# Linear attention: the output bias as a three-row bf16 product instead of a one-row f32 product

## The chip, the cores and the metric

One core of a Trainium2 chip runs the whole program in one launch. The metric is the device time of an execution in microseconds; for the kernel before it is the median of three runs, 836.19 us (835.83 to 836.57). Engines are named as in the profile: PE (TensorE, products), PEld (its loads of the stationary operand), DVE (VectorE), ACT (ScalarE), POOL (GpSimd), SP (the queue that issues most transfers).

## The reference

The input is 16 images of 128 channels and 16 x 16 positions, 4096 tokens of width 128. Five layers follow each other: a channel and position gate, an attention with biases, a windowed attention with a 16-expert layer of which two are chosen per token, a causal linear attention, and an 8-expert layer of which one is chosen. Only the linear attention matters here:

```
q = relu(x Wq) + eps;  k = relu(x Wk) + eps;  v = x Wv          (8 heads of 16)
out[n] = (sum_{m<=n} (q[n].k[m]) v[m]) / (sum_{m<=n} q[n].k[m])
y = out Wo + bo                                                  (128 wide)
```

y is added to the tokens, and the next layer's gate, a product of the normalised tokens with 8 columns, decides each token's expert.

## The kernel before, in words

The program is a row of stages; the one that the diff touches is `attend_linear`. It works image by image, 256 tokens each, 16 images, in slots `s` (`SLOTS` runs from -6 to 44), two slots to an image: `n = s // 2`, even and odd. Every engine's instructions are written out by hand in the order of the slots, and each engine runs its own list in that order; waits on semaphores tie the lists together. In one pass over a pair of slots PE does

- in each slot the scores of half the heads (L1301) and, one slot later, the weighting of the values with the masked scores (L1317);
- in an even slot the projection to q and k (L1275), a turn of the normalised heads (L1340), a turn of the incoming rows (L1264) and, every fourth slot from 12 on, a count of tokens per expert in bf16 (L1367, L1370, L1374);
- in an odd slot the output projection (L1354, L1355) of the image two before, the value projection (L1288) of the image after, and a turn of the heads (L1329).

ACT copies the scores out of the accumulators (L1407), makes keys (L1413), and copies turned tiles (L1420, L1425, L1433). POOL masks the scores to the causal half (L1239), computes reciprocal roots for the normalisation (L1223 and L1226 for rows that come in, L1231 and L1234 for rows that go out) and, from slot 13 on, scatters one tile of 128 rows a slot to its experts (L1217). DVE takes values (L1489, L1494), adds the output to logits and tokens (L1520, L1524), normalises heads (L1502, L1508) and rows (L1469), measures rows (L1454, L1458), makes q and k positive (L1479), and from slot 10 on chooses experts (L1538 to L1546) and places tokens (L1552 to L1558). At the end SP fills the experts' last rows (L1193) before the last stage begins.

The output projection makes 136 columns for each half image: 128 of the output and 8 of the gate, whose weights are folded into Wo. The bias is one row `out_bias` of 136 f32 numbers, put together by POOL at the stage's start (L1201, L1202). It is added on PE: a product of a one-row stationary of ones with that row opens the accumulation, and the product with the weights closes it:

```python
if n == 0:
    pe.wait_ge(bias_placed, 1)
for a in range(2):
    nc.tensor.matmul(out_part(a), consts["ones"][0:1, :], out_bias[:], start=True, stop=False)
    mm = nc.tensor.matmul(out_part(a), normedT[:, a, :], w["o"][:], start=False, stop=True)
```

An f32 product stands in the trace as two records of each kind, so L1354 has 64 for 16 images and two halves; a turn has one.

Of the kernel before, what the change touches and what calls it, by code (L numbers as in the profile page):

```python
# [6 lines left out]
BF16 = mybir.dt.bfloat16  # L7
INT32 = mybir.dt.int32
UINT32 = mybir.dt.uint32
ALU = mybir.AluOpType  # L10
# [3 lines left out]
C = 128  # L14
# [1056 lines left out]
def attend_linear(nc, xf, tokens, rows, slots, load_experts, w, consts, parity, o_bias, bias_gated, gate_bias, logits, top,  # L1071
# [11 lines left out]
    ident = consts["ident"]  # L1083
# [4 lines left out]
    GATED = C + E3  # L1088
    LATER = 13

    with stage(nc, "linear") as (sb, sem):
# [15 lines left out]
        roots_in = sb("roots_in", [128, 4, 2, 2])  # L1107
        rstd_in, std_in = roots_in[:, :, 0, :], roots_in[:, :, 1, :]
        power = sb("power", [128, 2, 2])
        out_bias = sb("out_bias", [1, GATED])  # L1110
        few = [128, TOGETHER, E3]
        before16 = sb("before16", [128, 128], BF16)
        ones16 = sb("ones16", [128, 128], BF16)
# [44 lines left out]
        rstd_ready = sem("rstd_ready")  # L1158
        rows_ready = sem("rows_ready")
        bias_placed = sem("bias_placed")  # L1160
        values_gated = sem("values_gated")
        logits_ready = sem("logits_ready")
        blank_set = sem("blank_set")
        counts_cast = sem("counts_cast")
# [10 lines left out]
        def runs(n):  # L1175
            return 0 <= n < IMAGES

        def out_part(a):

            return ps[:, TURN, 0:GATED] if a else ps[:, MISC, 2 * GATED:3 * GATED]  # L1180
# [3 lines left out]
        with nc.Block() as block:  # L1184
# [12 lines left out]
            @block.gpsimd  # L1197
            def _(pool):
                nc.gpsimd.memset(power[:, 0], -0.5)
                nc.gpsimd.memset(power[:, 1], 0.5).then_inc(zeros_set, 1)  # L1200
                nc.gpsimd.tensor_copy(out_bias[:, 0:C], o_bias[0:1, :])  # L1201
                nc.gpsimd.tensor_copy(out_bias[:, C:], bias_gated[0:1, :]).then_inc(bias_placed, 1)  # L1202
                nc.gpsimd.memset(vaug[:], 0.0).then_inc(zeros_set, 1)
                pool.wait_ge(zeros_set, 2)
                nc.gpsimd.memset(vaug[:, :, :, :, :, 16:17], 1.0).then_inc(zeros_set, 1)
                nc.gpsimd.memset(blank[:, 0:C], 0.0).then_inc(blank_set, 1)
                nc.gpsimd.memset(blank[:, C:C + 1], 1.0).then_inc(blank_set, 1)
                nc.gpsimd.tensor_copy(before16[:], consts["before"][:])
                nc.gpsimd.tensor_copy(ones16[:], consts["ones"][:]).then_inc(counts_cast, 1)
                signals.clear(pool)  # L1210

                def scatter(t):
                    pool.wait_ge(position_ready, t // TOGETHER + 1)
                    if t == 0:
                        pool.wait_ge(numbered, 1)
                    pool.wait_ge(rows_ready, t // 2 + 1)
                    nc.gpsimd.indirect_dma_start(  # L1217
                        out=slots[:, :], out_offset=bass.IndirectOffsetOnAxis(ap=position[:, t:t + 1], axis=0),
                        in_=rows[:, t, :], in_offset=None, bounds_check=BLANK_ROW - 1).then_inc(scattered, 16)

                def roots(n):
                    pool.wait_ge(spread_in_ready, n + 1)
                    nc.gpsimd.tensor_scalar(raised_in[:, n % 2], spread_in[:, n % 2, :, 1], LN_EPS, None, ALU.add)\  # L1223
                        .then_inc(eps_in_added, 1)
                    pool.wait_ge(eps_in_added, n + 1)
                    nc.gpsimd.tensor_tensor(roots_in[:, n % 4], raised_in[:, n % 2, None, :].to_broadcast([128, 2, 2]),  # L1226
                                            power[:], ALU.pow).then_inc(rstd_in_ready, 1)

                def root(n, from_, above, out, measured, added, done):
                    pool.wait_ge(measured, n + 1)  # L1230
                    nc.gpsimd.tensor_scalar(above[:, n % 2], from_[:, n % 2, :, 1], LN_EPS, None, ALU.add)\  # L1231
                        .then_inc(added, 1)
                    pool.wait_ge(added, n + 1)
                    nc.gpsimd.tensor_tensor(out[:, n % 4], above[:, n % 2], power[:, 0], ALU.pow).then_inc(done, 1)  # L1234

                def keep_causal(s):
                    pool.wait_ge(prob_ready, s + 1)
                    causal = prob[:, s % 2].rearrange("p r (b n) -> p (r b) n", b=2)[:, :, 0:128]
                    nc.gpsimd.affine_select(out=causal, in_=causal, pattern=[[0, 8], [1, 128]], base=0,  # L1239
                                            channel_multiplier=-1, compare_op=ALU.is_ge, fill=0.0)\  # L1240
                        .then_inc(masked, 1)

                for s in SLOTS:
                    n, odd = s // 2, s % 2
                    if 0 <= s < 2 * IMAGES:
                        keep_causal(s)
                    if not odd and runs(n + 3):
                        roots(n + 3)
                    if odd and runs(n - 3):
                        root(n - 3, spread, raised, rstd, spread_ready, eps_added, rstd_ready)  # L1250
                    if 0 <= s - LATER < TILES:
                        scatter(s - LATER)

            @block.tensor
            def _(pe):
# [87 lines left out]
                def project_out(n):  # L1343
                    pe.wait_ge(normedT_ready, n + 1)
                    pe.wait_ge(in_ready, min(n + 5, IMAGES))
                    pe.wait_ge(vaug_ready, min(n + 3, IMAGES))
                    if n >= 4:
                        pe.wait_ge(counts_read, (n - 4) // 2 + 1)
                    if n >= 1:
                        pe.wait_ge(tokens_ready, n)  # L1350
                    if n == 0:
                        pe.wait_ge(bias_placed, 1)
                    for a in range(2):
                        nc.tensor.matmul(out_part(a), consts["ones"][0:1, :], out_bias[:], start=True, stop=False)  # L1354
                        mm = nc.tensor.matmul(out_part(a), normedT[:, a, :], w["o"][:], start=False, stop=True)  # L1355
                    mm.then_inc(out_projected, 1)

# [93 lines left out]
            def _(dve):  # L1451
# [75 lines left out]
                link = link_on(dve, chained)  # L1527
# [21 lines left out]
                def place_tokens(g):  # L1549
# [8 lines left out]
                    nc.vector.tensor_copy(position[:, TOGETHER * g:TOGETHER * (g + 1)], place[:])\  # L1558
                        .then_inc(position_ready, 1)

                def list_tiles():
                    total, padded, end, jump = (ends[:, i, :] for i in range(4))
                    final = base[:, GROUPS, :]
                    nc.vector.tensor_copy(fill_row[:], final).then_inc(fills_known, 1)
                    link(nc.vector.tensor_tensor(total, final, base[:, 0, :], ALU.subtract))
                    link(nc.vector.tensor_scalar(ends_int[:], total, 127.0, None, ALU.add))
                    link(nc.vector.tensor_single_scalar(ends_int[:], ends_int[:], 7, ALU.arith_shift_right))
                    link(nc.vector.tensor_copy(padded, ends_int[:]))
                    link(nc.vector.tensor_tensor_scan(end, consts["ones"][:, 0:E3], padded, 0.0, ALU.mult, ALU.add))
                    link(nc.vector.tensor_scalar(jump, padded, -128.0, float(REGION), ALU.mult, ALU.add))  # L1570
                    shape = [128, S3, E3]
                    link(nc.vector.tensor_tensor(past[:], end[:, None, :].to_broadcast(shape),
                                                 consts["tile"][:, 0:S3, None].to_broadcast(shape), ALU.is_le))
                    link(nc.vector.tensor_tensor(jumps[:], past[:], jump[:, None, :].to_broadcast(shape), ALU.mult))
                    expert_at, jumped, row_at = (tile_at[:, i, :] for i in range(3))
                    link(nc.vector.tensor_reduce(out=expert_at, in_=past[:], axis=AX.X, op=ALU.add))
                    link(nc.vector.tensor_reduce(out=jumped, in_=jumps[:], axis=AX.X, op=ALU.add))
                    link(nc.vector.scalar_tensor_tensor(out=row_at, in0=consts["tile"][:, 0:S3], scalar=128.0,
                                                        in1=jumped, op0=ALU.mult, op1=ALU.add))
                    link(nc.vector.tensor_scalar(tile_expert[:], expert_at, float(E3 - 1), None, ALU.min))  # L1580
                    link(nc.vector.tensor_scalar(tile_row[:], row_at, float(BLANK_ROW), None, ALU.min))
# [4 lines left out]
                for s in SLOTS:  # L1586
                    n, odd = s // 2, s % 2
                    g = s // 4 - 3
                    if s % 4 == 1 and 0 <= g < GROUPS:
                        place_tokens(g)  # L1590
                    if s % 4 in (2, 3) and 0 <= g + 1 < GROUPS:
# [890 lines left out]
```

## Time and profile before

| | |
|---|---|
| median of three runs | 836.19 us |
| the profiled execution, its own time | 835.66 us |
| its span in the trace | 833.9 us |
| mean granted clock of PE in it | 0.916 |
| busy over the whole span | PE 683.3, PEld 511.7, DVE 603.5, ACT 408.9, POOL 428.3 us |
| the linear stage | from 577.95 to 732.5 us |
| first and last L1354 | 604.1 and 713.5 us |

Times in the rows are microseconds from the span's start. A row of the timeline has the start, the length, the engine, the line, the operation, what it writes and reads, how many were merged, and in brackets how long the engine was idle ahead of it and what ended that. PE's products overlap, so the distance from start to start says more than a length. Shares over the whole span mix five stages with different limits, so the stage is read by itself.

### The profile page before, as it was taken

Reading aid. Unit: us, or ns where it says so; the run is one execution under the profiler, and the core shown is the slowest. Engines: PE = TensorE matmul, PEld = TensorE weight load, DVE = VectorE, ACT = ScalarE, POOL = GpSimd, SP = SyncE. Lnnn points to the kernel's source line nnn. Section 1 sums busy time; section 2 is a strip of 40 time slices with the busy share of each in tenths; the row PEclk is TensorE's granted clock in tenths of the full one; section 3 lists DMA queues with packets and bytes.
Section 4 is the critical chain, followed back from the end, with each engine's and each line's share of the span. In section 5 each row is a group of like instructions: output and inputs, shape, how many; then the busy total and the mean of one; then the engine's idle time right before and its main releaser. Section 6 shows DMA issues by size and latency. Waiting matters only on the chain. (4 is left out here: it accounts for less than half of the span.)

```text
span 833.9 us, 20896 instructions
## 1 busy us (share of the span) xinstructions
PE 683.3 (82%) x7055; PEld 511.7 (61%) x7057; DVE 603.5 (72%) x1723; ACT 408.9 (49%) x795; POOL 428.3 (51%) x570
## 2 busy tenths in 40 slices
PE   1688899999999999898556898773999999269994
PEld 0254556666666656555356787761677776169992
DVE  4764578887877878886797888767567775557764
ACT  1543556655664544444273666530666665044432
POOL 0436013333338878888306777701556887615551
PEclk9979999999999999999566999986999999579995
DMA  7910000000000000000001222412600000122216
GB/s 212 328 45 1 3 2 2 3 3 2 3 2 4 3 15 15 17 22 21 26 1 39 55 52 55 47 9 67 165 2 8 18 21 25 58 59 69 67 44 202
DMA packets 42316, 37.38 MB, mean 45 GB/s; under 512 B 8947, under 2 KB 34536, under 8 KB 42212
## 3 DMA queue, kind: packets, MB, share of 16 engines
q1 hardware_dynamic: 35300, 24.55, 10.4%
q0 software_dynamic: 4800, 9.40, 4.9%
q10 hardware_dynamic: 2112, 2.10, 0.8%
q8 instruction: 59, 0.97, 0.5%
q14 instruction: 45, 0.37, 0.1%
HBM read 26.76 MB, written 9.46 MB: 43 GB/s over the span
## 5 line engine op out<-in xcount | busy, mean ns | idle before, releaser
L954 DVE TENSOR_REDUCE attend_negmax<-ps 128x4 f32<-128x1024 f32 (+1 forms) x128 | 139.5, 1090 | 75.0 <-PE ps L752 74.6
L889 ACT ACTIVATE attend_prob<-ps 128x1024 f32<-128x1024 f32 (+1 forms) x128 | 110.9, 866 | 138.6 <-PE ps L762 138.6
L752 PE MATMUL ps<-attend_key,attend_query 32*128 32x256 f32 (+2 forms) x1024 | 124.8, 360 | 13.2 <-DVE attend_negmax L954 12.1
L762 PE MATMUL ps<-attend_query,attend_key 32*128 32x256 f32 (+2 forms) x1024 | 125.3, 360 | 1.6 <-ACT attend_prob L889 1.6
L752 PEld LDWEIGHTS ps<-attend_key,attend_query 32*128 32x128 f32 x1024 | 79.6, 184 | 53.9 <-issue 46.0
L1895 POOL DMA_INDIRECT sums_xs<-table,sums_source x79 | 77.2, 977 | 52.6 <-DVE sums_source L1829 28.8
L762 PEld LDWEIGHTS ps<-attend_query,attend_key 32*128 32x128 f32 x1024 | 88.6, 185 | 3.0 <-issue 2.9
L1655 PE MATMUL ps<-sums_xT,sums_own 128*128 128x128 f32 x632 | 84.0, 280 | 0.0
L1655 PEld LDWEIGHTS ps<-sums_xT,sums_own 128*128 128x128 f32 x632 | 78.4, 195 | 0.0
L678 POOL TENSOR_SCALAR attend_raised<-attend_spread 128x2 f32<-128x2 f32 x32 | 7.5, 235 | 122.6 <-DVE attend_spread L1014 122.5
L1955 ACT ACTIVATE sums_hidden<-ps 128x512 f32<-128x512 f32 x79 | 47.2, 598 | 34.0 <-PE ps L1655 33.3
L2126 POOL DMA_INDIRECT outputs<-expert_y,expert_token x39 | 37.9, 972 | 50.0 <-DVE expert_y L2232 48.0
L804 PE MATMUL ps<-attend_prob,attend_vaug 128*32 128x256 f32 (+2 forms) x1024 | 59.6, 351 | 1.9 <-POOL attend_prob L672 1.9
L1407 ACT ACTIVATE linear_prob<-ps 128x1536 f32<-128x1536 f32 x32 | 46.1, 1442 | 27.7 <-PE ps L1301 27.7
L1965 DVE TENSOR_REDUCE partial<-sums_hidden 128x4 f32<-128x512 f32 x79 | 53.8, 681 | 4.6 <-ACT sums_hidden L1955 2.0
L668 POOL TENSOR_SCALAR_AFFINE_SELECT attend_prob<-attend_prob 128x512 f32<-128x512 f32 x64 | 44.9, 701 | 20.1 <-ACT attend_prob L889 20.1
L1239 POOL TENSOR_SCALAR_AFFINE_SELECT linear_prob<-linear_prob 128x1024 f32<-128x1024 f32 x32 | 35.2, 1101 | 26.4 <-ACT linear_prob L1407 26.2
L1644 DVE COPY sums_own<-w1T 128x512 f32 x79 | 35.3, 447 | 17.0 <-PE ps L1655 11.8
L698 POOL TENSOR_SCALAR rows<-tokens,attend_spread,attend_rstd 128x128 f32<-128x128 f32 x56 | 45.1, 814 | 1.3
L2217 ACT ACTIVATE expert_hidden<-expert_before 128x512 f32<-128x512 f32 x39 | 24.6, 630 | 42.0 <-DVE expert_before L2258 42.0
L672 POOL TENSOR_SCALAR_AFFINE_SELECT attend_prob<-attend_prob 128x512 f32<-128x512 f32 x64 | 40.9, 639 | 4.4
L1655 PE MATMUL ps<-expert_xT,expert_own 128*128 128x128 f32 x312 | 42.9, 282 | 0.0
(368 smaller groups left out, 1586.7 us busy)
## 6 DMA issues: line engine op xcount, KB each, us to landing
attend_query<-attend_negmaxT SPq DMA_DIRECT2D x512, 0.5 KB
w<-in_L_ffn_w SPq DMA_DIRECT2D x1, 4096.0 KB, 27.9
expert_xs<-slots SPq DMA_DIRECT2D x39, 64.5 KB, 1.9
x<-in_x ACTq DMA_DIRECT2D x4, 512.0 KB, 7.3
table<-rows SPq DMA_DIRECT2D x16, 128.0 KB
experts<-in_L_ffn_W SPq DMA_DIRECT2D x1, 2048.0 KB, 8.4
experts<-in_L_ffn_W SPq DMA_DIRECT2D x4, 512.0 KB, 9.5
rows<-outputs SPq DMA_DIRECT2D x8, 256.0 KB, 4.9
```

The source lines that it names most:

```text
L668: nc.gpsimd.affine_select(out=causal, in_=causal, pattern=[[0, 2], [0, 2], [1, 128]], base=0, channel_multiplier=-1, compare_op=ALU.is_ge, ...
L698: last = nc.gpsimd.tensor_scalar(rows[:, t, 0:C], tokens[:, t, :], spread[:, n % 2, a, 0:1], rstd[:, n, a:a + 1], ALU.subtract, ALU.mult)
L752: return nc.tensor.matmul(ps[:, SCORE + i, at:at + width], query[rows, n % 3, odd, a * 128:(a + 1) * 128], key[rows, n % 3, odd, from_:fro ...
L762: return nc.tensor.matmul(ps[:, KEY_SCORE + i, at:at + width], key[rows, n % 3, odd, b * 128:(b + 1) * 128], query[rows, n % 3, odd, from_ ...
L804: mm = nc.tensor.matmul(ps[32 * r:32 * r + 32, HEADS, c:c + width], vaug[:, n % 3, b, g, r, :], of_pair(n, 2 * g + r // 2)[:, r % 2, at:at ...
L889: nc.scalar.activation(of_pair(t // 4, t % 4)[:, :, 0:wide], ps[:, KEY_SCORE:KEY_SCORE + 2, 0:wide], ACT.Exp).then_inc(prob_ready, 1)
L954: last = nc.vector.tensor_reduce(out=negmax[:, s % 2, 0:4].rearrange("p (a r) -> p r a", a=2), in_=ps[:, SCORE:SCORE + 2, 0:2 * width].rea ...
L1407: nc.scalar.activation(prob[:, s % 2, :, 0:384], ps[:, SCORE:SCORE + 4, 0:384], ACT.Copy).then_inc(prob_ready, 1)
L1655: mm = nc.tensor.matmul(ps[:, bank + r % 2, c * 128:(c + 1) * 128], own[:, r % ring, c * 128:(c + 1) * 128], xT[:, r % 4, :], start=True, ...
L1895: nc.gpsimd.indirect_dma_start(out=xs[:, s % RING, :], out_offset=None, in_=table[:, :], in_offset=bass.IndirectOffsetOnAxis(ap=source[:, ...
L1955: nc.scalar.activation(hidden[:, r % 2, :], ps[:, UP + r % 2, :], ACT.Silu).then_inc(hidden_ready, 1)
L1965: nc.vector.tensor_reduce(out=partial[:, bass.ds(s, 1), :].rearrange("p s c -> p (s c)"), in_=hidden[:, r % 2, :].rearrange("p (c n) -> p ...
```

## The change

`out_bias` gets three equal rows. Once, at the head of slot 1 of its list, DVE splits the bias into three bf16 pieces: it rounds the f32 row to bf16, subtracts that from the row, rounds what is left, and so on; in each step the piece is multiplied with a column of the identity that keeps one of the three rows, and the three are added to one tile `bias_pieces` of 3 x 136 bf16. The three pieces have the f32 number as their sum. On PE a stationary of three rows of bf16 ones (`ones16`, which existed for the counts) times `bias_pieces` opens the accumulation. The product with the weights stays f32.

```diff
-        out_bias = sb("out_bias", [1, GATED])
+        out_bias = sb("out_bias", [3, GATED])
+        bias_left = sb("bias_left", [3, GATED])
+        bias_piece = sb("bias_piece", [3, GATED], BF16)
+        bias_pieces = sb("bias_pieces", [3, GATED], BF16)
...
-                nc.gpsimd.tensor_copy(out_bias[:, 0:C], o_bias[0:1, :])
-                nc.gpsimd.tensor_copy(out_bias[:, C:], bias_gated[0:1, :]).then_inc(bias_placed, 1)
+                nc.gpsimd.tensor_copy(out_bias[:, 0:C], o_bias[0:3, :])
+                nc.gpsimd.tensor_copy(out_bias[:, C:], bias_gated[0:3, :]).then_inc(bias_placed, 1)
...
                     if n == 0:
-                        pe.wait_ge(bias_placed, 1)
+                        pe.wait_ge(bias_split, 1)
+                        pe.wait_ge(counts_cast, 1)
                     for a in range(2):
-                        nc.tensor.matmul(out_part(a), consts["ones"][0:1, :], out_bias[:], start=True, stop=False)
+                        nc.tensor.matmul(out_part(a), ones16[0:3, :], bias_pieces[:], start=True, stop=False)
...
+                def split_bias():
+
+                    dve.wait_ge(bias_placed, 1)
+                    for i in range(3):
+                        from_ = out_bias if i == 0 else bias_left
+                        link(nc.vector.tensor_copy(bias_piece[:], from_[:]))
+                        if i < 2:
+                            link(nc.vector.tensor_tensor(bias_left[:], from_[:], bias_piece[:], ALU.subtract))
+                        mask = consts["ident"][0:3, i:i + 1]
+                        if i == 0:
+                            link(nc.vector.tensor_scalar(bias_pieces[:], bias_piece[:], mask, None, ALU.mult))
+                        else:
+                            last = nc.vector.scalar_tensor_tensor(out=bias_pieces[:], in0=bias_piece[:], scalar=mask,
+                                                                  in1=bias_pieces[:], op0=ALU.mult, op1=ALU.add)
+                            if i == 1:
+                                link(last)
+                    last.then_inc(bias_split, 1)
...
+                    if s == 1:
+                        split_bias()
```

`link` lets the next DVE instruction wait for the one it wraps.

On DVE, between q and k made positive in slot 0 and the row normalisation that opens slot 1, the kernel before has:

```order
L1458 BN_AGGR linear_spread_in<-linear_stats_in 128x2 x2
L1479 TENSOR_SCALAR linear_full<-ps 128x512
L1469 TENSOR_SCALAR rows<-tokens,linear_spread_in,linear_roots_in 128x128 x2
L1489 TENSOR_TENSOR logits<-ps,linear_roots_in 128x16
L1494 COPY linear_vaug<-ps 128x8x16 x2
```

and the changed one (its lines are 5 further down here):

```order
L1484 TENSOR_SCALAR linear_full<-ps 128x512
L1571 CAST linear_bias_piece<-linear_out_bias 3x136
L1573 TENSOR_TENSOR linear_bias_left<-linear_out_bias,linear_bias_piece 3x136
L1576 TENSOR_SCALAR linear_bias_pieces<-linear_bias_piece,const_all 3x136
L1571 CAST linear_bias_piece<-linear_bias_left 3x136
L1573 TENSOR_TENSOR linear_bias_left<-linear_bias_left,linear_bias_piece 3x136
L1578 SCALAR_TENSOR_TENSOR linear_bias_pieces<-linear_bias_piece,const_all,linear_bias_pieces 3x136
L1571 CAST linear_bias_piece<-linear_bias_left 3x136
L1578 SCALAR_TENSOR_TENSOR linear_bias_pieces<-linear_bias_piece,const_all,linear_bias_pieces 3x136
L1474 TENSOR_SCALAR rows<-tokens,linear_spread_in,linear_roots_in 128x128 x2
L1494 TENSOR_TENSOR logits<-ps,linear_roots_in 128x16
```

Eight instructions come in between; the others keep their order. On PE the first output projection of the changed kernel, in slot 5, reads

```order
L1321 MATMUL ps<-linear_prob,linear_vaug 32x128 x4
L1359 MATMUL ps<-linear_bias_pieces,linear_ones 128x136
L1360 MATMUL ps<-wo,linear_normedT 128x136
L1359 MATMUL ps<-linear_bias_pieces,linear_ones 128x136
L1360 MATMUL ps<-wo,linear_normedT 128x136
L1292 MATMUL ps<-wv,xf 128x136 x2
```

where before L1354 stood with `linear_out_bias` and `const_all` as operands; nothing on PE is moved.

## Rows read from the trace of the kernel before

**Rows 1.** Windows: length; busy PE, PEld, DVE, ACT, POOL (count); PE clock; DMA.

```profile
650.00:660.00 10.00, 10.00 (x111) 7.61 (x113) 7.29 (x38) 6.26 (x8) 8.26 (x11) 1.00 0.07 21
660.00:670.00 10.00, 9.68 (x131) 7.31 (x124) 7.39 (x38) 6.23 (x8) 9.12 (x12) 1.00 0.05 16
710.00:720.00 10.00, 4.20 (x26) 2.71 (x26) 7.19 (x39) 0.38 (x1) 6.81 (x10) 0.53 0.11 34
```

**Rows 2.** Timeline of PE: start, length, line; image 8's output projection.

```profile
664.32 0.86 PE L1317 MATMUL ps<-linear_prob,linear_vaug 128*32 128x256 f32 x16 [0.17 <-POOL linear_prob L1239]
665.11 0.49 PE L1354 MATMUL ps<-linear_out_bias,const_all 1*128 1x136 f32 x2
665.53 0.50 PE L1355 MATMUL ps<-wo,linear_normedT 128*128 128x136 f32 x2
665.96 0.49 PE L1354 MATMUL ps<-linear_out_bias,const_all 1*128 1x136 f32 x2
...
667.18 0.60 PE L1329 MATMUL ps<-const_all,linear_heads 128*128 128x128 f32 x4
```

**Rows 3.** Timeline of PE: the first bias product of images 0 and 1.

```profile
604.14 0.49 PE L1354 MATMUL ps<-linear_out_bias,const_all 1*128 1x136 f32 x2
...
611.55 0.49 PE L1354 MATMUL ps<-linear_out_bias,const_all 1*128 1x136 f32 x2
```

**Rows 4.** Timeline of all engines, 650 to 668: the loop of two images.

```profile
651.90 0.17 DVE L1489 TENSOR_TENSOR logits<-ps,linear_roots_in 128x16 f32<-128x16 f32 x1 [1.19 <-PE ps L1288]
...
657.09 1.09 ACT L1413 ACTIVATE linear_key<-linear_full,query_scale 128x256 f32<-128x256 f32 x2 [0.90 <-DVE linear_full L1479]
658.09 1.43 ACT L1407 ACTIVATE linear_prob<-ps 128x1536 f32<-128x1536 f32 x1
...
659.60 1.09 POOL L1239 TENSOR_SCALAR_AFFINE_SELECT linear_prob<-linear_prob 128x1024 f32<-128x1024 f32 x1 [0.34 <-ACT linear_prob L1407]
...
660.74 0.59 PEld L1317 LDWEIGHTS ps<-linear_prob,linear_vaug 128*32 128x32 f32 x16 [0.33 <-POOL linear_prob L1239]
...
663.07 1.11 POOL L1239 TENSOR_SCALAR_AFFINE_SELECT linear_prob<-linear_prob 128x1024 f32<-128x1024 f32 x1
...
667.38 0.17 DVE L1489 TENSOR_TENSOR logits<-ps,linear_roots_in 128x16 f32<-128x16 f32 x1 [1.19 <-PE ps L1288]
```

**Rows 5.** PE in an earlier stage: bf16 products of 160 columns, and that window.

```profile
425.72 2.29 PE L1763 MATMUL ps<-rows,xf 128*128 128x160 bf16 x16 [3.92 <-ACT rows L1753]
...
425.00:428.00 3.00, 2.28 (x16) 2.00 (x16) 3.00 (x2) 2.24 (x15) 0.00 (x0) 0.50 0.01 3
```

**Rows 6.** Groups by line, PE, 590 to 710: count, busy, mean ns, idle.

```profile
L1329 PE MATMUL ps<-const_all,linear_heads 128*128 128x128 f32 x64 | 9.6, 272 | 0.0
```

**Rows 7.** Timeline, the stage's tail: POOL and one row of DVE.

```profile
703.25 1.08 POOL L1239 TENSOR_SCALAR_AFFINE_SELECT linear_prob<-linear_prob 128x1024 f32<-128x1024 f32 x1 [0.38 <-ACT linear_prob L1407]
...
704.63 0.72 POOL L1234 TENSOR_TENSOR linear_rstd<-linear_raised,linear_power 128x2 f32<-128x2 f32 x1
...
705.70 0.60 DVE L1469 TENSOR_SCALAR rows<-tokens,linear_spread,linear_rstd 128x128 f32<-128x128 f32 x2
...
712.65 0.22 POOL L1231 TENSOR_SCALAR linear_raised<-linear_spread 128x2 f32<-128x2 f32 x1 [1.08 <-DVE linear_spread L1458]
...
716.58 0.22 POOL L1231 TENSOR_SCALAR linear_raised<-linear_spread 128x2 f32<-128x2 f32 x1 [0.35 <-DVE linear_spread L1458]
```

**Rows 8.** Timeline around slot 1, and two chained instructions of DVE later on.

```profile
590.05 1.10 POOL L1239 TENSOR_SCALAR_AFFINE_SELECT linear_prob<-linear_prob 128x1024 f32<-128x1024 f32 x1 [2.80 <-ACT linear_prob L1407]
...
592.52 1.37 DVE L1469 TENSOR_SCALAR rows<-tokens,linear_spread_in,linear_roots_in 128x128 f32<-128x128 f32 x2 [2.35 <-POOL linear_roots_in L1226]
...
595.62 0.38 PE L1264 MATMUL ps<-const_all,rows 128*128 128x128 f32 x2
...
669.66 0.18 DVE L1538 TENSOR_TENSOR logits<-logits,linear_rstd 128x32 f32<-128x32 f32 x1
669.87 0.19 DVE L1539 TENSOR_TENSOR logits<-logits,gate_bias 128x32 f32<-128x32 f32 x1
```

More of the change, by code:

```diff
@@ L1160, in attend_linear @@
         bias_placed = sem("bias_placed")
+        bias_split = sem("bias_split")
         values_gated = sem("values_gated")
```

## The prediction

> **What bounds the kernel now.** The stage-wide view first: the windows of ten microseconds [rows 1]. In the linear-attention stage TensorE (PE) is busy 9.68 to 10.00 us of every 10 at the granted clock 1.00, that is 2.4 GHz; VectorE (DVE) has 7.3 to 7.4, GpSimd (POOL) 8.26 to 9.12. The stage's tail is another regime: in 710 to 720 PE is busy 4.20 at 0.53. A busy PE is not yet a bound PE, since the ends of its products are modelled, so I read PE's timeline next [rows 2]: the output projection of one image is bias product, weight product, bias, weight, each starting where the one before lets it. A bias product (L1354, two f32 passes) takes from 665.11 to 665.53, 0.42 us, as long as the 128-row one behind it (0.43). That is 0.85 us of bias in an image, 13.6 us in 16. The question is on how many images they lie on the path.
>
> Image periods answer it. Images 0 to 1 are 7.41 us apart [rows 3], with no wait in that stretch of PE's timeline: there PE alone is the bound. Later I followed one loop through all engines [rows 4]. DVE waits 1.19 us for the value projection L1288 and starts at 651.90; its list runs through to L1479, which ACT awaits, 0.90 late, for the keys at 657.09 and, behind them, the scores' copy (until 659.52); POOL, 0.34 late, masks at 659.60. This holds PE: the weight load of L1317 at 660.74 has waited 0.33 for POOL. POOL goes on without a gap (root, scatter) to the next mask at 663.07 to 664.18, for which PE waits again (L1317, 664.32 [rows 2]); then output projection, value projection, and DVE waits its 1.19 until 667.38. So two images are one loop of 667.38 - 651.90 = 15.48 us, and of the two output projections in it only one lies on it: the other ends ahead of a wait for POOL.
>
> **The change part by part.**
>
> *The bias product.* It becomes one bf16 pass of 136 columns against a bf16 stationary. The trace has no such product at full clock. Lower end: sixteen bf16 products of 160 columns take 2.29 us at the clock 0.50 [rows 5], 0.143 each; for 136 columns at full clock 0.143 x 136/160 / 2 = 0.061. Upper end: half of today's, one f32 pass, 0.21. What stands behind it is an f32 weight load that a 0.06 us product can't cover. The four turns of L1329 have each their own f32 load: 0.60 us for four with a mean of 272 ns for one gives (0.60 - 0.272)/3 = 0.11 from one to the next [rows 2, 6]. I take 0.11, nearest in form. Then an image saves 2 x (0.425 - 0.11) = 0.63 us; the ends are 0.42 and 0.73.
>
> The Trainium skill (TensorE: Matmul & The Clock Gate, section Back-to-back issue gap) puts a stream of load and product pairs at 128 columns near 81 ns. By that figure an image would save 0.69, an estimate, and the sum below would be 0.5 us larger; no run here shows the form yet.
>
> *Where it counts.* Images 0, 1 and 2: PE bound, 3 x 0.63. From image 3 on the scoring of tokens joins in DVE's queue and the loop of two images holds; images 4, 6, 8, 10 and 12 lie on it, 5 x 0.63; images 3, 5, 7, 9 and 11 I cost at nothing, as their time turns into longer waits for POOL. Together 8 x 0.63 = 5.04 us. What is late next in the loop: it falls to 14.85 per pair; POOL's own work in 15.48 us is (8.26 + 9.12)/20 x 15.48 = 13.5 plus four gaps of some 0.2 ahead of scatters, 14.3 [rows 1], so POOL comes close but does not yet close the loop.
>
> *The tail.* The last three projections (13, 14, 15) are on a chain PE, DVE, PE, but POOL runs beside them with scatters and roots, nearly without a gap from its last mask (703.25): it is idle only 1.08 us ahead of 712.65 and 0.35 ahead of 716.58 [rows 7]. The tail can give at most 1.43. Of image 13, DVE's row normalisation at 705.70 needs POOL's root, which ends at 705.35, and can come 0.3 earlier; image 14 adds 0.63: 0.93 on the first idle. The second idle, 0.35, is used up by image 15, whose two bias products run at half clock and shrink by more than that. Sum 0.93 + 0.35 = 1.28. The rest after 716.58, up to the fills that SP issues, moves along.
>
> *The split.* Eight small DVE instructions, each waiting for the one before, at s = 1, once. Two chained ones of 32 elements start 0.21 apart [rows 8]; for 136 elements the nearest row is the row normalisation of 128, two in 0.60 [rows 7], 0.30 each, so 8 x 0.32 = 2.6 us. In front of that place DVE is idle 2.35 us (L1469 at 592.52 waits for POOL) [rows 8]. Queued behind the split are those row normalisations, awaited by PE's turn L1264 at 595.62, 1.7 us after they end. Cover 2.35 + 1.7 against 2.6: I take 0.1 us for jitter. If the cover goes, the price is what the split runs beyond it: L1469 itself took 1.37 there against 0.60 elsewhere [rows 7, 8] while POOL ran a mask; if three of the eight are held up by a POOL instruction of about 1.0 us each (the mask at 590.05 is 1.10), the split takes 5.6 and costs 5.6 - 2.35 - 1.7 = 1.6 us. Ends 0 and 1.6.
>
> The Trainium skill (SBUF — State Buffer, section Who interferes with whom) has VectorE's casts, scalar operations and two-input operations contend with GpSimd for one port pair, the later one blocked until the first ends. The 1.37 agrees. All eight are of these kinds, so by the rule the sum would move toward the 1.6 end.
>
> *Waits and POOL's copies.* The new waits on the split and on the ones in bf16 stand ahead of the first projection at 604.14 [rows 3], some ten microseconds after the split's end by this reckoning; POOL's two copies run on three rows instead of one at the stage's start, where PE has no work yet. The order on PE is untouched.
>
> *Sum.* 5.04 + 1.28 - 0.1 = 6.2 us. The profiled execution took 835.66 (span 833.90 and 1.76 around it), 0.53 below the median 836.19; the sum gives 829.4 against it and **830.0** against the median, which I take. Ends: 8 x 0.73 + 1.43 = 7.3 (828.9), and 8 x 0.42 + 1.07 (a tail of 0.3 + 0.42 + 0.35) - 1.6 = 2.8 (833.4).
>
> **Rivals.**
> - *PE bounds everywhere.* If the waits for POOL in the loop were only where slack shows up, images 0 to 12 would all pay: 13 x 0.63 + 1.28 - 0.1 = 9.4, 826.8. For it: PE busy at 10.00 of 10. Against: the 0.33 and 0.17 waits for POOL. Chance 0.10.
> - *The bf16 product is no shorter than an f32 pass.* 8 x 0.42 + 1.07 - 0.1 = 4.3, 831.9. For it: no bf16 product of this width stands between f32 ones in this trace. Against: those at half clock [rows 5]. Chance 0.13.
> - *The split is blocked by POOL*: 6.2 - 1.5 = 4.7, 831.5. For it: 1.37 against 0.60. Chance 0.10.
> - *POOL closes the loop on itself.* Then only images 0 to 2 and little of the tail pay, 1.9 to 2.2: 834.1. For it 9.12 of 10 in one window, against it the 0.34 idle ahead of its mask. Chance 0.05.
> - *Slower: the granted clock falls inside the stage.* PE now waits longer at each second image. If those waits dropped it to 0.50, as the waits did at 710, PE's work of an image, 7.41 - 0.63 = 6.8 us, would take 13.6; from one such image on the gain is gone, and one pair gives 830.0 + 13.6 = 843.6. Against: windows at 9.68 busy hold 1.00, and a wait of 0.6 more in 15 keeps PE far above the 4.20 of 10 of the tail. Chance 0.04.
>
> **How the numbers follow.** Forecast 0.58, the rivals 0.10, 0.13, 0.10, 0.05 and 0.04. Range 827.0 to 833.2: it takes in the ends of the bias product and the split, the three runs' own spread (835.83 to 836.57), and leaves out most of the first and the last two rivals. 0.2% (1.7 us) is about what a measurement here can tell from no change. Faster by more: 0.91; within: 0.05, from the case of POOL's loop and bad ends of two costs at once; slower: 0.04.
>
> **What would show it.** Bias products of about 0.11 us from start to start; image periods near 6.8 early, pairs near 14.85 in the middle; the wait of PE's L1317 for POOL grown by about 0.6 in each second image; in the tail POOL without idle ahead of its last two roots; the split between 590 and 593.5 and PE's turn at its old distance. Wrong would be: pairs of 14.2 (PE bounds), pairs still at 15.5 (POOL closes the loop), a clock under 1.00 between 595 and 700, or a split longer than 4 us.

## The result: 0.3% slower

The changed kernel takes 838.95 us (median of 17 runs, 836.86 to 842.21) against 836.19 us of the kernel before; the ratio is 1.0033, with a 95% interval of 1.002 to 1.0047. The forecast was 830.0, so the sign is wrong. The profiled execution took 840.7 us with a span of 839.0. Lines of the changed kernel stand 4 or 5 further down than before: the bias product is L1359, choose's first half L1543 to L1546, POOL's mask L1243, ACT's copy of the scores L1412.

First the page of after, with the span, busy time by engine, and three of the rows in 40 slices (tenths of each slice):

```profile
span 839.0 us, 20843 instructions
PE 680.6 (81%) x7025; PEld 506.3 (60%) x7025; DVE 610.6 (73%) x1731; ACT 408.3 (49%) x795; POOL 427.2 (51%) x570
PE   1688899999999999998556898773998998269994
DVE  4764578778877778887798888766677776657774
PEclk9979899999999999999566999995999999569997
```

PE is busy 2.7 us less than before, as the change intends, and DVE 7.1 us more (603.5 before), though the split is only eight small instructions. Something on DVE has become longer.

The span is 5.1 us longer. Of that, 2.65 lie ahead of the stage, in code that is the same in both (DVE's first instruction of the stage comes at 580.65 instead of 578.00), and the executions of before differ among themselves by more than that (833.89 to 839.12); 3.0 lie in the stage, 0.2 of it ahead of the first bias product, and behind it after is 0.5 shorter. The 3.0 agree with the medians, which are 2.76 apart. To find them I cut the stage at the first bias product of an image, the landmark of [rows 3]. All times are distances from start to start in the profiled executions, the last one up to the end of the last scatter:

| kernel | images 0 to 3 | 3 to 13 | 13 to 15 | 15 to the end | pairs from image 3 on |
|---|---|---|---|---|---|
| before | 22.23 | 76.27 | 8.93 | 16.58 | 15.21, 15.45, 15.48, 15.49, 14.64 |
| after | 20.68 | 81.13 | 8.92 | 16.04 | 16.21, 17.80, 15.38, 16.51, 15.23 |

The first three images give 1.55, as forecast in kind; the ten in the middle, which were to give 3.15, cost 4.86.

The bias product itself does what it should. PE's timeline of after, image 0; it answers to [rows 2, 3]:

```profile
607.01 0.23 PE L1359 MATMUL ps<-linear_bias_pieces,linear_ones 3*128 3x136 bf16 x1
607.17 0.50 PE L1360 MATMUL ps<-wo,linear_normedT 128*128 128x136 f32 x2
607.60 0.23 PE L1359 MATMUL ps<-linear_bias_pieces,linear_ones 3*128 3x136 bf16 x1
607.76 0.50 PE L1360 MATMUL ps<-wo,linear_normedT 128*128 128x136 f32 x2
```

From L1359 to L1360 it is 0.16 us where it was 0.42. What became longer shows in choose's first half. That is four operations of DVE: the logits times the root (L1543), plus the gate's bias (L1544), their maximum (L1545), and is_equal (L1546), which compares the logits with it. A line for the addition and one for is_equal, with count, duration in ns as shortest/median/longest, and first and last start. First the kernel before, then the changed one:

```profile
L1539 DVE TENSOR_TENSOR logits<-logits,gate_bias x8: 191/192/193, 623.7 to 718.4; 128x32 f32<-128x32 f32 x8
L1541 DVE TENSOR_TENSOR linear_scratch<-logits,top x8: 191/191/193, 624.1 to 718.8; 128x32 f32<-128x32 f32 x8
```

```profile
L1544 DVE TENSOR_TENSOR logits<-logits,gate_bias x8: 191/191/1790, 625.5 to 724.1; 128x32 f32<-128x32 f32 x8
L1546 DVE TENSOR_TENSOR linear_scratch<-logits,top x8: 191/193/1298, 625.9 to 724.6; 128x32 f32<-128x32 f32 x8
```

An operation on 32 elements takes 0.19 us, and now in some images 1.3 or 1.8. Four are long: 0.74 at 625.90, 1.79 at 641.22, 1.30 at 674.90 and 1.30 at 691.40; over the usual 0.19 that is 0.55 + 1.60 + 1.11 + 1.11 = 4.37 us. The timeline shows what they have in common. All engines of after around the second and the fourth:

```profile
639.63 1.45 ACT L1412 ACTIVATE linear_prob<-ps 128x1536 f32<-128x1536 f32 x1 [1.34 <-PE ps L1305]
640.49 0.60 DVE L1474 TENSOR_SCALAR rows<-tokens,linear_spread,linear_rstd 128x128 f32<-128x128 f32 x2 [0.47 <-POOL linear_rstd L1238]
640.69 1.14 POOL L1221 DMA_INDIRECT slots<-rows,linear_position  x1 [0.24 <-issue]
641.01 0.18 DVE L1543 TENSOR_TENSOR logits<-logits,linear_rstd 128x32 f32<-128x32 f32 x1
641.22 1.79 DVE L1544 TENSOR_TENSOR logits<-logits,gate_bias 128x32 f32<-128x32 f32 x1
641.86 1.10 POOL L1243 TENSOR_SCALAR_AFFINE_SELECT linear_prob<-linear_prob 128x1024 f32<-128x1024 f32 x1
...
691.40 1.30 DVE L1546 TENSOR_TENSOR linear_scratch<-logits,top 128x32 f32<-128x32 f32 x1
691.55 1.10 POOL L1243 TENSOR_SCALAR_AFFINE_SELECT linear_prob<-linear_prob 128x1024 f32<-128x1024 f32 x1
```

L1544 ends at 643.01 and the mask at 642.96; L1546 at 692.70, the mask at 692.65. Each long operation lasts until POOL's causal mask is through. Each reads two tensors from SBUF. Operations with one of them in PSUM (L1529, 16 times, 0.28 us), a reduction (L1545 at 625.68, 0.18) and batch-norm statistics (L1459, 17 times, at most 0.30) start inside masks and keep their lengths. And all four start later than ACT's copy of the scores ends, for which the mask waits: 641.22 against 639.63 + 1.45 = 641.08. In the kernel before the same meeting, with the row normalisation (L1469) that stands ahead of choose, looks so:

```profile
653.31 1.45 ACT L1407 ACTIVATE linear_prob<-ps 128x1536 f32<-128x1536 f32 x1 [2.08 <-PE ps L1301]
653.62 0.63 DVE L1469 TENSOR_SCALAR rows<-tokens,linear_spread,linear_rstd 128x128 f32<-128x128 f32 x2
654.83 0.19 DVE L1541 TENSOR_TENSOR linear_scratch<-logits,top 128x32 f32<-128x32 f32 x1
654.85 1.13 POOL L1239 TENSOR_SCALAR_AFFINE_SELECT linear_prob<-linear_prob 128x1024 f32<-128x1024 f32 x1
```

The copy ends at 654.76, is_equal starts 0.07 later and the mask 0.02 behind it. In all six images of before in which they meet, is_equal starts 0.03 to 0.08 us after the copy: it slips in each time. In after the shorter projection brings score and copy 0.53 forward, but choose can't follow: the row normalisation ahead of it on DVE waits for POOL's root (0.47 at 640.49), where before it did not wait. So is_equal starts 0.52 after the copy in three of these images, and is caught; in the one at 641.22 the operation two ahead of it is. In the other two, at 659.50 and 706.74, it starts 0.08 and 0.03 after the copy and passes.

What follows is on the loop of [rows 4]. After, further on; the second fence has two windows, each with its length, the busy time of PE, PEld, DVE, ACT and POOL, PE's granted clock, and DMA:

```profile
645.52 1.09 ACT L1418 ACTIVATE linear_key<-linear_full,query_scale 128x256 f32<-128x256 f32 x2 [2.91 <-DVE linear_full L1484]
646.71 0.63 PE L1333 MATMUL ps<-const_all,linear_heads 128*128 128x128 f32 x4 [1.11 <-issue]
648.09 0.94 PE L1305 MATMUL ps<-linear_full,linear_key 32*128 32x256 f32 x16 [0.75 <-ACT linear_prob L1412]
```

```profile
645.00:649.00 4.00, 2.14 (x26) 1.59 (x24) 3.24 (x16) 2.42 (x3) 3.38 (x4) 1.00 0.05 17
649.00:652.00 3.00, 2.86 (x22) 1.78 (x20) 1.77 (x10) 2.05 (x2) 2.70 (x5) 0.50 0.02 5
```

ACT waits 2.91 us for the late DVE (0.90 before), PE stands, busy 2.14 of 4 us, and then its granted clock is 0.50, 1.2 GHz, for three microseconds. Before, the windows from 604 to 703 all show 1.00. That pair of images is the worst one, 17.80.

### The profile page after: what moved, and what is told of

Read it like the earlier page. It is cut to its first block and busy times, and to the rows that moved or that the text cites. A ratio compares the mean times of both kernels' runs of the same rounds, so it can differ in the third digit from the quotient of the medians.

```text
span 839.0 us, 20843 instructions
## 1 busy us (share of the span) xinstructions
PE 680.6 (81%) x7025; PEld 506.3 (60%) x7025; DVE 610.6 (73%) x1731; ACT 408.3 (49%) x795; POOL 427.2 (51%) x570
## 5 line engine op out<-in xcount | busy, mean ns | idle before, releaser
L752 PE MATMUL ps<-attend_key,attend_query 32*128 32x256 f32 (+2 forms) x1024 | 126.7, 364 | 13.0 <-DVE attend_negmax L954 12.1
L762 PE MATMUL ps<-attend_query,attend_key 32*128 32x256 f32 (+2 forms) x1024 | 127.1, 364 | 1.9 <-ACT attend_prob L889 1.9
L1412 ACT ACTIVATE linear_prob<-ps 128x1536 f32<-128x1536 f32 x32 | 46.1, 1441 | 23.3 <-PE ps L1305 23.3
L1243 POOL TENSOR_SCALAR_AFFINE_SELECT linear_prob<-linear_prob 128x1024 f32<-128x1024 f32 x32 | 35.1, 1096 | 26.6 <-ACT linear_prob L1412 26.3
```

The source lines that it names most:

```text
L752: return nc.tensor.matmul(ps[:, SCORE + i, at:at + width], query[rows, n % 3, odd, a * 128:(a + 1) * 128], key[rows, n % 3, odd, from_:fro ...
L762: return nc.tensor.matmul(ps[:, KEY_SCORE + i, at:at + width], key[rows, n % 3, odd, b * 128:(b + 1) * 128], query[rows, n % 3, odd, from_ ...
L1412: nc.scalar.activation(prob[:, s % 2, :, 0:384], ps[:, SCORE:SCORE + 4, 0:384], ACT.Copy).then_inc(prob_ready, 1)
```

## Experiments

Theory A is the one read above: the shorter product shifts POOL's mask against choose, whose two-input operations are then held until the mask ends. Its rivals: the split costs (B); nothing in the change does, the earlier stages vary (C); a bf16 product between f32 ones costs by itself (D). "Pairs" are those of the table above.

**One half of the change at a time.** The split alone, the product back in f32:

```diff
-nc.tensor.matmul(out_part(a), ones16[0:3, :], bias_pieces[:], start=True, stop=False)
+nc.tensor.matmul(out_part(a), consts["ones"][0:1, :], out_bias[0:1, :], start=True, stop=False)
```

> The changed kernel with the product of the bias back to one f32 row; of the change only the split on DVE is left. Theory A (the shorter product moves the phase of POOL's mask against DVE's choose operations, and a choose operation with two SBUF inputs then waits for the whole mask): the phase is that of the kernel before, no choose operation over 0.3 us, pairs of images 15.5 us, ratio 0.999 to 1.001. Theory B (the split, 8 more DVE instructions at the stage's start, is what costs): ratio about 1.003. Theory C (no cause in the change; the earlier stages vary): ratio as near 1.003 as 1.000, without any blocked choose operation.

Measured: ratio 0.9995 (0.9977 to 1.0013), longest is_equal 193 ns, pairs 15.21, 15.45, 15.47, 15.47. The split costs nothing that can be measured, and B falls. The product alone, on the kernel before:

```diff
-out_bias = sb("out_bias", [1, GATED])
+bias_row = sb("bias_row", [1, GATED], BF16)
...
-nc.tensor.matmul(out_part(a), consts["ones"][0:1, :], out_bias[:], start=True, stop=False)
+nc.tensor.matmul(out_part(a), ones16[0:1, :], bias_row[:], start=True, stop=False)
```

> The kernel before with the bias rounded to bf16 once and added by a one-row bf16 product; the second and third pieces of the bias are left out, and there is no split on DVE. Theory A: the product is as short as in the changed kernel, so the same phase and the same blocked choose operations (1 to 1.8 us each, three or four of them), ratio about 1.003 (1.001 to 1.005). Theory B (the split costs): the forecast's gain comes, about 5 us less, ratio 0.994. Theory C: ratio about 0.994 to 1.000 and no blocked operation.

Measured: 1.0038 (1.0022 to 1.0054). Two lines of its groups:

```profile
L1540 DVE TENSOR_TENSOR logits<-logits,gate_bias x8: 191/192/1780, 624.1 to 724.1; 128x32 f32<-128x32 f32 x8
L1542 DVE TENSOR_TENSOR linear_scratch<-logits,top x8: 191/470/1303, 624.6 to 724.6; 128x32 f32<-128x32 f32 x8
```

Five long operations, pairs of 16.22, 17.70, 16.50, 17.44. The whole loss comes with the product, and C falls: it is there in another kernel, with the same mark.

**More work on PE.** The bf16 product issued three times:

```diff
 for a in range(2):
+    for _ in range(2):
+        nc.tensor.matmul(out_part(a), ones16[0:3, :], bias_pieces[:], start=True, stop=True)
     nc.tensor.matmul(out_part(a), ones16[0:3, :], bias_pieces[:], start=True, stop=False)
```

> The changed kernel with the bf16 product of the bias issued three times, two of them overwritten, so that the bias takes about as long on TensorE as the f32 one did (3 x 0.16 = 0.48 us against 0.42). Theory A: a longer product brings the old phase back: no blocked choose operation, pairs of 15.5 us, ratio 0.999 to 1.002, so three times the work is not slower than once. Theory B (the split costs) : ratio 1.003 or more. Theory D (the bf16 product between f32 ones costs by itself): three of them cost more than one, ratio 1.006 or more.

Measured: 1.0028 (1.0013 to 1.0044). My expectation missed, in its premise: the early images are 7.12 us apart, not 7.41. The two repeats in each half cost 0.24 an image, not the 4 x 0.16 = 0.64 that I gave them, so 0.29 of the shift is left, and five is_equal are long (1.11 to 1.34), with pairs of 16.19, 16.50, 16.50 and 17.43. It speaks against D all the same, since three are not slower than one. With six (`range(5)`) the shift is gone:

> The changed kernel with the bf16 product of the bias issued six times, five of them overwritten. Three of them showed a period of 7.12 us per image against 6.88 for one, so 0.12 for each more; six give 6.88 + 5 x 0.12 = 7.48, just over the 7.41 of the kernel before. Theory A: the phase is that of the kernel before, no choose operation over 0.3 us, pairs of 15.5 us, ratio 0.999 to 1.002: six products not slower than one or three. Theory D (bf16 products between f32 ones cost by themselves): slower than one and three, 1.006 or more.

Measured: 1.0004 (0.9989 to 1.002), period 7.48, pairs 15.26, 15.50, 15.50, 15.50. Its is_equal, and PE at image 1's projection:

```profile
L1548 DVE TENSOR_TENSOR linear_scratch<-logits,top x8: 191/192/193, 623.8 to 719.1; 128x32 f32<-128x32 f32 x8
```

```profile
611.08 0.46 PE L1360 MATMUL ps<-linear_bias_pieces,linear_ones 3*128 3x136 bf16 x5
611.38 0.22 PE L1361 MATMUL ps<-linear_bias_pieces,linear_ones 3*128 3x136 bf16 x1
611.53 0.50 PE L1362 MATMUL ps<-wo,linear_normedT 128*128 128x136 f32 x2
```

With six products in place of one the kernel runs at the old time: what decides is when copy and mask come, not how much PE does.

**The hold made without the change.** The kernel before, with two DVE reductions ahead of choose's first half, and then behind it:

```diff
+def spend():
+    for i in range(2):
+        nc.vector.tensor_reduce(out=spent[:, i:i + 1], in_=consts["tile"][:, 0:128], axis=AX.X, op=ALU.max)
...
 if s % 4 == 2 and 0 <= g + 1 < GROUPS:
+    spend()
     choose(g + 1, False)
```

> The kernel before, its f32 product of the bias untouched, with two DVE reductions of 128 elements (one SBUF input each, some 0.3 us together, results unused) ahead of choose's first half in the even slot. Theory A (a choose operation with two SBUF inputs that starts more than about 0.08 us after ACT's copy of the scores has ended waits until POOL's mask is through): is_equal now starts about 0.35 us after the copy and takes 1.0 to 1.4 us in five or six images, several us in all, ratio 1.003 to 1.010. Rival (the bf16 product is what costs, or DVE is simply late by what is added): no operation blocked, at most 0.3 us in each of 6 pairs, ratio 1.000 to 1.002.

Measured: 1.0063 (1.0038 to 1.0088); is_equal starts 0.41 to 0.46 after the copy in six images and is held in each:

```profile
L1542 DVE TENSOR_TENSOR linear_scratch<-logits,top x8: 191/785/957, 625.4 to 726.2; 128x32 f32<-128x32 f32 x8
```

It took 0.78 to 0.96, a little under my 1.0 to 1.4, as the mask had already begun.

> The kernel before with the same two DVE reductions as in the run with the delay, which gave 1.0063, but behind choose's first half instead of ahead of it. Theory A: is_equal keeps its start 0.03 to 0.08 us after ACT's copy, no operation is blocked, and the reductions cost at most their own 0.3 to 0.4 us in six pairs, ratio 1.000 to 1.003. Rival (what is added to DVE costs wherever it stands): 1.005 or more, as ahead of choose.

Measured: 1.0038 (1.0024 to 1.0052), the median above my range, but with no operation held:

```profile
L1542 DVE TENSOR_TENSOR linear_scratch<-logits,top x8: 191/191/194, 625.6 to 722.5; 128x32 f32<-128x32 f32 x8
```

The two reductions take 0.40 from start to start, and the pairs are 0.38 longer (15.84 to 15.86 in the middle), so DVE's own time lies on the loop almost fully. The difference of the two, 0.0025 or 2 us, is the hold: ahead, middle pairs of 16.45 to 16.61, behind, 15.85. The rival is only half refuted by the times; the long operations, in the one and not in the other, decide it.

**The mask's read taken away.** POOL fills the same elements instead of masking them, so these two kernels leave the causal mask out, one of them the changed kernel and the other, as its partner, the kernel before:

```diff
-nc.gpsimd.affine_select(out=causal, in_=causal, pattern=[[0, 8], [1, 128]], base=0,
-                        channel_multiplier=-1, compare_op=ALU.is_ge, fill=0.0)\
-    .then_inc(masked, 1)
+nc.gpsimd.memset(causal, 1.0).then_inc(masked, 1)
```

> The changed kernel with POOL's causal mask replaced by a POOL fill of the same 128x1024 elements, at the same waits and signals: the fill writes SBUF but reads nothing. The mask itself is left out. Theory A with the rule that only a POOL instruction that reads SBUF holds up DVE's second input: no choose operation over 0.3 us although is_equal starts inside the fill, pairs about 14.3 to 14.8 us, ratio 0.990 to 0.994. Were POOL's write enough to hold DVE up: blocked operations as in the changed kernel, ratio 1.001 to 1.004. Theories in which the mask plays no part: ratio 1.003 less at most what a faster fill gives back, 0.1 us per image.

> The kernel before with the same fill in place of POOL's causal mask, which is left out: the partner of the changed kernel with the fill. Theory A: there was no blocked operation to remove, so only what a fill shorter than the mask gives back: ratio 0.995 to 1.000. The change is then worth its forecast 4 to 6 us between these two. Theories in which the mask plays no part: the changed kernel with the fill is slower than this one by 2 to 3 us, as the changed kernel is than the kernel before.

Measured: 0.9914 (0.9892 to 0.9937) and 0.9977 (0.9961 to 0.9993), medians 830.03 and 835.06. Between the two the change is worth 5.0 us. Pairs are 14.89 to 14.93, a little over my 14.3 to 14.8. In the changed one:

```profile
L1544 DVE TENSOR_TENSOR linear_scratch<-logits,top x8: 191/192/193, 624.0 to 714.7; 128x32 f32<-128x32 f32 x8
```

```profile
591.68 0.95 POOL L1243 MEMSET linear_prob<- 128x1024 f32 x1 [2.75 <-ACT linear_prob L1410]
591.72 0.98 DVE L1569 CAST linear_bias_piece<-linear_out_bias 3x136 bf16<-3x136 f32 x1
...
623.87 0.95 POOL L1243 MEMSET linear_prob<- 128x1024 f32 x1 [1.08 <-ACT linear_prob L1410]
624.01 0.19 DVE L1544 TENSOR_TENSOR linear_scratch<-logits,top 128x32 f32<-128x32 f32 x1
653.84 0.19 DVE L1544 TENSOR_TENSOR linear_scratch<-logits,top 128x32 f32<-128x32 f32 x1
653.96 0.97 POOL L1243 MEMSET linear_prob<- 128x1024 f32 x1
```

At 624.01 is_equal starts inside the fill, at 653.84 just ahead of it (0.38 after the copy, which ends at 653.46), and both times it takes 0.19. In five images it starts 0.20 to 0.43 after the copy, late enough to be held by a mask, and passes. In four of the five it starts while POOL's scatter runs, so the scatter is not what holds. The fill stands at the mask's place and runs nearly as long; only its read is missing. A cast of the split, with one input, is held by the fill as by the mask (0.98 against 0.22): it is the two-input operations that the read of POOL decides on. This is the run that settles A.

**Choose moved.** The first half of choose behind DVE's L1484, in the changed kernel and in the kernel before:

```diff
-if s % 4 in (2, 3) and 0 <= g + 1 < GROUPS:
-    choose(g + 1, s % 4 == 3)
+if s % 4 == 3 and 0 <= g + 1 < GROUPS:
+    choose(g + 1, True)
...
     take_full(n + 1)
+    if s % 4 == 2 and 0 <= g + 1 < GROUPS:
+        choose(g + 1, False)
```

> The changed kernel with the first half of choose (logits by the root, plus the gate's bias, maximum, is_equal) moved behind DVE's copy of the full product in the same image, away from the start of POOL's mask. Theory A: no operation of choose blocked by the mask, pairs of images at two PE-bound images (2 x 6.88 = 13.8 to 14.4 us), 4 to 6 pairs shorter by 1.1 to 1.6 us, ratio 0.990 to 0.994 (828 to 831 us). Theories B, C and D have the cost elsewhere: ratio 1.003, or at best the 0.4 us per pair that the move itself takes off the loop, 1.000.

> The kernel before with choose's first half moved behind DVE's copy of the full product, as in the changed kernel with the late choose, which ran at 0.991. Theory A: there was no blocked operation here, so the move only takes choose's 0.9 us out of the loop of two images, until TensorE's own two images bound them: 2 x 7.41 + 0.27 = 15.1 us instead of 15.48, five pairs, 2 us, ratio 0.996 to 0.999; the change to the bias product is then worth 4 to 5 us behind the move. Rival (the whole gain was the move's): ratio 0.991 here too, and the change worth nothing.

Measured: 0.9911 (0.9887 to 0.9935), 830.43 us, and 0.9983 (0.9972 to 0.9994). Pairs are 14.58 to 14.77 (somewhat over my 13.8 to 14.4) and 15.00. The move by itself gives 1.4 us; behind it the change gives 0.9911/0.9983 = 0.9928, 6.0 us (the two medians as they stand, 835.24 and 830.43, are 4.8 apart). The first of the two leaves nothing out and is the fastest such kernel. It missed its expectation in one point: two operations of choose are still held, 0.71 at 683.73 and 0.97 at 697.04, where the phase has drifted so far that the new place meets a mask too. Its partner has two as well, 0.32 at 687.63 and 0.97 at 701.75.

The profiled stages of those that carry the argument, cut as before:

| kernel | images 0 to 3 | 3 to 13 | 13 to 15 | 15 to the end |
|---|---|---|---|---|
| before, fill for mask | 22.23 | 74.82 | 9.27 | 16.57 |
| after, fill for mask | 20.65 | 73.44 | 8.23 | 16.11 |
| before, choose late | 22.23 | 74.60 | 9.05 | 16.72 |
| after, choose late | 20.68 | 72.18 | 8.23 | 15.83 |

## Why the prediction was wrong, step by step

*The bias product* was the right kind of gain, mis-sized: 0.11 taken, 0.16 measured ahead of an f32 weight load, so 0.53 an image instead of 0.63. The run with six products shows the lower end too: (611.38 - 611.08)/5 = 0.06 from one bf16 product to the next. The Trainium skill's figure of near 81 ns (TensorE: Matmul & The Clock Gate, Back-to-back issue gap) lies between the two numbers.

*Images 0, 1 and 2* gave 1.55 of 1.89, by that term.

*The loop of two images* is the step that failed, at "what is late next in the loop". I answered it with a sum of POOL's work, 14.3 of 15.48, and costed images 3, 5, ..., 11 at nothing, "as their time turns into longer waits for POOL". But the time saved there moved the scores' copy and the mask, and the mask met choose. An engine's total doesn't show that; is_equal's start 0.07 after the copy, in the trace of before, does. 3.15 to gain became 4.86 to lose: four pairs longer by 1.00, 2.35, 1.02 and 0.59, one shorter by 0.10. The holds at 625.90, 641.22, 674.90 and 691.40 each stand just ahead of one of the longer pairs (from images 3, 5, 9 and 11); ahead of the pair from image 7, the shorter one, is_equal passed.

Held operations alone don't make up the 2.35. Behind a hold of 1.30 us a pair in the middle is 16.50 at full clock, both with the product alone and with three products, and 17.44 and 17.43 where the clock fell (0.72 in a window of six us, 0.87 and 0.90 in two of five and ten), so 0.9 goes with the clock. The 17.80 here and the 17.70 with the product alone stand behind holds of 1.79 and 1.78.

Even with the hold gone or mostly gone this term was too large: 1.38 with the fill, 2.42 with choose late, so 0.28 to 0.48 a pair, not 0.63. With choose late it is POOL that holds the loop. From one root for the incoming rows to the one two images later its list takes 14.58 us, with no idle time but four gaps of 0.20 ahead of scatters:

```profile
648.13 1.10 POOL L1230 TENSOR_TENSOR linear_roots_in<-linear_raised_in,linear_power 128x4 f32<-128x4 f32 x1
662.71 1.10 POOL L1230 TENSOR_TENSOR linear_roots_in<-linear_raised_in,linear_power 128x4 f32<-128x4 f32 x1
```

My sum for it was 14.3. So the rival in which POOL closes the loop, at 0.05, is what stops the gain once choose is out of the way, though not what lost time in the changed kernel. With the fill POOL is still idle 0.64 and 0.33 in a pair; there DVE's row normalisation waits 1.15 for POOL's root (660.57), where in the partner it waits 0.41 (662.02). That loop I did not follow further.

*The tail* gave 8.93 + 16.58 - 8.92 - 16.04 = 0.55 of 1.28; with the fill it gave 1.50, with choose late 1.71. The difference to the product alone, which gave 1.16, goes with the clock: in after it is 0.50 from 713.9 to 717.7, from inside image 14's output projection on (its second weight product takes 0.82 instead of 0.50), and images 14 and 15 are 4.50 apart; with the product alone it fell 1.9 us after that projection began, and they are 3.81 apart.

*The split* took longer than I took it to, and cost nothing. DVE and POOL in after:

```profile
592.95 1.10 POOL L1243 TENSOR_SCALAR_AFFINE_SELECT linear_prob<-linear_prob 128x1024 f32<-128x1024 f32 x1 [3.05 <-ACT linear_prob L1412]
592.98 1.15 DVE L1571 CAST linear_bias_piece<-linear_out_bias 3x136 bf16<-3x136 f32 x1
594.76 0.22 DVE L1571 CAST linear_bias_piece<-linear_bias_left 3x136 bf16<-3x136 f32 x1
595.60 1.09 POOL L1243 TENSOR_SCALAR_AFFINE_SELECT linear_prob<-linear_prob 128x1024 f32<-128x1024 f32 x1 [0.22 <-ACT linear_prob L1412]
595.72 1.04 DVE L1571 CAST linear_bias_piece<-linear_bias_left 3x136 bf16<-3x136 f32 x1
597.08 0.59 DVE L1474 TENSOR_SCALAR rows<-tokens,linear_spread_in,linear_roots_in 128x128 f32<-128x128 f32 x2
598.50 0.38 PE L1268 MATMUL ps<-const_all,rows 128*128 128x128 f32 x2
```

Two of its casts are held by masks, 1.15 and 1.04 against 0.22, and it runs 4.1 us from 592.98 instead of 2.6. That is the hold of [rows 8] that I priced at up to 1.6 us. I had also named a split longer than 4 us as a sign of being wrong; it came, and the run with the split alone shows no cost. The row normalisation ends at 597.67 and PE's turn starts at 598.50, so of the 1.7 us of cover in [rows 8] 0.8 is left. I had the mechanism in hand here, and applied it to the eight new instructions alone, not to the older ones that the change moves against POOL.

The rule I drew on, from the Trainium skill (SBUF — State Buffer, Who interferes with whom), is that a VectorE instruction with two SBUF inputs contends with a GpSimd instruction that reads SBUF and not with one that only writes, and that the later one blocks fully. The trace agrees for the mask and the fill: held to the mask's end with the mask (643.01 and 642.96), not at all with the fill (193 ns at most). The prediction had left out the condition that POOL reads. The same section counts casts among those that can take both ports for one tensor and so contend with GpSimd; the cast held by the fill agrees. It does not show for every instruction of POOL: inside POOL's root L1230 (128x4, two SBUF inputs, recorded at 1.03 and 1.04 us) the cast at 594.76 keeps its 0.22 and a two-input operation, L1561 at 636.04, its 0.19; there the measurement decides. Used on choose, the rule would have been the rival for "slower" that I lacked.

*The rivals.* The one on the slower side named the clock, at 0.04 and 843.6. The clock did fall to 0.50, for 3 us and not for a whole image, behind a hold and not ahead of it, and with the fill or with choose late it stays at 1.00 from 592 to 703; its price is some 0.9 for a pair, not 13.6. No rival had a moved instruction of POOL in it. A chance of 0.91 for "faster" rested on a sum whose every term assumed that what is off the path keeps still.

## What to carry to other kernels

Time saved on an engine that then waits is not "nothing": it moves what that engine triggers. Before costing it at zero, list which instructions of DVE and POOL will meet at their new times, and look in the trace of before for operations that now escape one another by a few hundredths of a microsecond. Where one of them has two SBUF inputs and the other is a long one that reads SBUF, as the mask does here, move one of the two away, as the late choose does, and only then collect the gain.

## What the runs showed of the hardware that I had not expected

The hold can begin before POOL's mask does in the records. At 641.22 POOL is still at its scatter (640.69 to 641.83) and the mask starts at 641.86, yet L1544 is held from the start; at 691.40 it is 0.15 early. The scatter alone holds nothing: L1544 at 659.06 starts inside one and keeps 0.19, and with the fill is_equal at 638.91 starts inside one 0.43 after the copy and keeps 0.19. What all cases share is that the copy for which the mask waits has ended: operations that started up to 0.08 us after its end passed, those from 0.08 on were held (0.08 was seen both ways: with three products 623.24 was held, with the product alone 674.13 was not). Whether POOL has the mask already begun by then or the records are late these runs don't show.

One operation held for 1.6 us on DVE, busy 73% of the span, can cost more than itself: the pair behind it is 2.35 longer. PE stood still for 1.9 of 4 us, and was then granted 0.50 for 3 us.
